# Whole value product of a pair of heads in the last of its four steps and none in the third

**Trace summary.** One profiled execution on the slowest core, in us unless ns is written; L12 is line 12 of the kernel. 1 busy time (PEld: TensorE's weight loads), 2 busy tenths in 40 slices (PEclk: granted clock), 3 DMA queues, 4 the chain that ended last, 5 costly groups with the idle time before them and its releaser, 6 DMA issues. The chain is left out here.

```text
span 2074.5 us, 41239 instructions
## 1 busy us (share of the span) xinstructions
PE 1905.4 (92%) x10484; PEld 1034.3 (50%) x10484; DVE 1496.0 (72%) x2434; ACT 1453.1 (70%) x3455; POOL 1318.8 (64%) x1517
## 2 busy tenths in 40 slices
PE   7799999999999999999999999999999999957395
PEld 2455454545455445454554555454555555525394
DVE  6677777777778687867777777777777877746475
ACT  4577778777777777777777777877777777723185
POOL 1567677676767675757676767666675767563453
PEclk9899999999999999999999999999999999978698
DMA  8477867687868676777777776878687767760243
GB/s 323 116 186 180 197 166 186 165 202 172 197 166 202 167 190 162 194 192 182 176 186 194 171 186 167 203 170 196 160 207 167 188 165 195 185 185 2 78 127 92
DMA packets 174706, 360.03 MB, mean 174 GB/s; under 512 B 41031, under 2 KB 82222, under 8 KB 173408
## 3 DMA queue, kind: packets, MB, share of 16 engines
q1 hardware_dynamic: 172064, 358.39, 69.6%
q0 software_dynamic: 2496, 0.33, 0.1%
HBM read 70.50 MB, written 18.19 MB: 43 GB/s over the span
## 5 line engine op out<-in xcount | busy, mean ns | idle before, releaser
L706 ACT ACTIVATE PR<-SB,MIN 128x512 f32<-128x512 f32 x1024 | 696.2, 687 | 370.2 <-DVE MIN L918 363.4
L918 DVE TENSOR_REDUCE MIN<-SB 128x2 f32<-128x1024 f32 x512 | 626.3, 1223 | 378.1 <-PE SB L1249 371.6
L518 POOL TENSOR_SCALAR PR<-PR,RC 128x512 f32<-128x512 f32 x770 | 526.1, 698 | 533.8 <-DVE RC L923 533.6
L934 DVE STREAM_TRANSPOSE TR<-PR 128x1024 f32<-128x1024 f32 x514 | 630.5, 1227 | 25.4 <-POOL PR L518 19.8
L1262 PE MATMUL PVB<-PT,VV 128*64 128x512 f32 x2080 | 506.5, 608 | 14.4 <-DMA PT<-TR 14.3
L1249 PE MATMUL SB<-KH,QH 64*128 64x512 f32 x1024 | 256.0, 496 | 36.7 <-ACT PR L706 33.6
L1194 PE MATMUL PJ<-HTC,WQKV 128*128 128x512 f32 x516 | 257.1, 620 | 13.1 <-DVE F L939 12.3
L1249 PEld LDWEIGHTS SB<-KH,QH 64*128 64x128 f32 x1024 | 95.5, 183 | 346.9 <-issue 209.8
L1262 PEld LDWEIGHTS PVB<-PT,VV 128*64 128x64 f32 x2080 | 128.6, 136 | 260.0 <-issue 259.9
L706 ACT ACTIVATION_READ_ACCUMULATOR PR<-SB,MIN 128x1 f32 x1024 | 205.8, 201 | 0.0
L1249 PE MATMUL SB<-KH,QL 64*128 64x512 f32 x1024 | 203.3, 393 | 0.0
(11 more groups left out here) (188 smaller groups left out, 2206.3 us busy)
## 6 DMA issues: line engine op xcount, KB each, us to landing
PT<-TR SPq DMA_DIRECT2D x2064, 128.0 KB, 2.4
KK<-keys_of_positions SPq DMA_DIRECT2D x131, 256.0 KB, 2.7
keys_of_positions<-PT SPq DMA_DIRECT2D x8, 1024.0 KB, 5.2
WQKV<-in SPq DMA_DIRECT2D x40, 192.0 KB, 3.6
PT<-in SPq DMA_DIRECT2D x23, 322.0 KB, 2.9
Y<-H SPq DMA_DIRECT2D x16, 256.0 KB, 2.8
WP<-in SPq DMA_DIRECT2D x15, 256.0 KB, 4.3
F<-expert_rows SPq DMA_DIRECT2D x23, 132.0 KB, 2.7
```

The source lines that it names most:

```text
L518: last = nc.gpsimd.tensor_scalar(pr, pr, RC[:, n % 4, h:h + 1], 1.0, ALU.mult, ALU.mult)
L706: nc.scalar.activation(PR[:, n % 4, h, :], SB[n % 2][:, h * 512:h * 512 + 512], ACT.Exp, bias=MIN[:, n % 4, h:h + 1], scale=-1.0, accum_ou ...
L918: v.tensor_reduce(MIN[:, n % 4, :], SB[n % 2][:, :].rearrange("p (h s) -> p h s", h=2), AX_X, ALU.min).then_inc(min_ok, 1)
L934: v.transpose(TR[:, p % 2, :, :, q, :].rearrange("p j a r -> p a j r"), PR[:, n % 4, :, :].rearrange("p h (k j r) -> p (h k) j r", k=KT, r ...
```

**Old kernel.**

- median of 3 runs: 2078.21 us (2077.49 to 2079.49)
- the profiled execution: 2076.35 us, its span 2074.5 us
- granted TensorE clock, mean: 0.972 of full speed
- TensorE busy: 1905.4 us, 92%
- VectorE busy: 1496.0 us, 72%
- ScalarE busy: 1453.1 us, 70%
- GpSimd busy: 1318.8 us, 64%
- DMA engines, mean share in 1300 to 1500 us: 0.75

**Computes.**

```python
qkv = h @ W_qkv[i]
q, k, val = jnp.split(qkv, 3, axis=-1)
...
kr = (r @ W_r[i]).reshape(s_len, H, DH)
AC = jnp.einsum('bqhd,bkhd->bhqk', q + u, k)
BD = jnp.einsum('bqhd,khd->bhqk', q + v, kr)
prob = jax.nn.softmax((AC + BD) * inv_sqrt_d, axis=-1)
vec = jnp.einsum('bhqk,bkhd->bqhd', prob, val).reshape(b, s_len, H * DH)
h = layer_norm(h + vec @ W_o[i], ln1_g[i], ln1_b[i])
ff = jax.nn.relu(h @ W_ff1[i] + b_ff1[i]) @ W_ff2[i] + b_ff2[i]
h = layer_norm(ff, ln2_g[i], ln2_b[i])
```

**Change tried.** The step q = 2 of a pair has no value product any more, and the step q = 3 has both halves, one after the other. All else, waits and signals within the halves too, is the same.

```diff
                 for n in range(STEPS):
                     p, q = divmod(n, KT)
                     scores(n, steps, loads, pairs)
-                    if q >= 2:
-                        values(p - 2, q - 2, pairs, moves)
+                    if q == 3:
+                        for half in range(2):
+                            values(p - 2, half, pairs, moves)
                     for key in FILLS_AT[n]:
```

**Predicted.** The prediction took the tensor engine to set the pace in the attention loop. Its terms, 11 + 18 - 8 - 7 = 14 us off 2078, gave 2064 us, with a range from 2045 to 2083 us.

**Effect.** New time over old: 0.9911, so faster.

The kernel takes 2059.09 us (median of 4 runs, 2057.9 to 2063.8), the one before in the same comparison 2078.32 us: a ratio of 0.9911 with a 95% interval of 0.9899 to 0.9924, 19.2 us or 0.9% faster. The span of the profiled execution went from 2074.5 to 2056.9 us. TensorE's busy time fell from 1905.4 to 1881.6 us with the same 10484 matrix instructions.

What follows compares the result with a forecast made beforehand.

Steps and rivals of the forecast that it cites:

- TensorE sets the pace: Attention loop: the tensor engine runs back to back, 1.13 us a score product and 1.86 us a value half.
- the joined halves: Value product: getting in and out, 0.14 us, falls away once a pair, 18 us saved over 128 pairs.
- the later start against the transfers: Value product starts 1.13 us later against its operand's transfers; waits of 14.3 us fall to about 3, saving 11 us.
- waits of the exponentials: Step 3's scores wait for step 1's exponentials, 0.06 us a pair, 8 us lost.
- the long step 3: Vector and scalar engines catch up in step 3; the next pair's operands hang on unmoved step 2; no size given.
- the first f1 product: Feed-forward product behind step 2's scores, once an item, waits 0.45 us for its operand's copy, 7 us over 16 items.

**Why the change made the kernel faster, and by more than was forecast.**

The main cause is that TensorE changes over less often between its two kinds of product. The scores are fp32r products on 64 rows of the array and all columns, the value product is fp32 on all rows and 64 columns. Two halves of the value product at different places take 1.87 us each, one behind the other 3.59: 0.15 us less in each of 128 pairs, 19 us. Two score products in a row take 2.11 in place of 2.25 us: some 0.15 us in the 80 pairs where no feed-forward product stands between them, 12 us. The proof is in the kernel that put the first half into the middle of step 3's scores, late but apart: with one round trip more in each pair it took 2090.27 us against 2059.09, and its step 3 5.01 against 4.65 us, with the waits for transfers unchanged (8.3 and 8.1 us). Three round trips more made step 3 5.75 us. So a round trip costs 0.36 us in that kernel, and the one that the change takes out of a pair gave 0.30, as the first part of a score product still takes 0.28 us behind another score product, where a later part takes 0.23.

The later start of the value product is a condition of this gain, more than a gain of its own. With the halves of one pair of the eight put back into steps 2 and 3 the waits for transfers in the trace went from 8.1 us to 18.7 us (pair 2) and 25.4 us (pair 3): in a faster loop the transfers land later against the steps, 2.09 us behind the start of step 2's scores in pair 3 where it was 0.89, and a half that is due 1.13 us behind that start waits. No kernel with the joins and the early start told the two apart: with the whole product in step 2 other waits took the time to 2186.29 us.

What it is in the change-over that costs isn't isolated by a run, as shape and number format change together between scores and values. The traces point to the shape: before the change the first-layer product f1 (fp32, the whole array) takes 0.95 us from start to start behind the output projection, which has its shape, and 1.06 behind the value product, which is fp32 too but has another. The Trainium skill, "TensorEngine Tiling (Array Packing)", Key Properties, says that changing the tiling mode, unlike changing the tile within one, drains the engine. The traces agree as far as they go, with 0.30 to 0.36 us a round trip; that a drain is what takes this time isn't shown.

Point by point, as the prediction had it:

- It said that TensorE sets the pace around the change. This held, except at the ends of pairs 3 and 7 of an item, where the next scores wait for other engines (1.1 and 1.0 us in most items of the trace of after).
- It counted 0.14 us a pair for the joined halves, 18 us. It measured 0.15, 19 us. This step was right in mechanism and size.
- It counted nothing for the two score products that now follow each other. This is the term it left out: 12 us. The trace of before would have shown it, in the same way as for the halves: the first part of a score product takes 0.34 us there and a later one 0.23.
- It counted 11 us for the later start against the transfers. The waits fell from 14.3 to 8.1 us, 6 us: this term was too large, as it took the transfers to land as early as before, and they slip in the faster loop. After the change each remaining wait is in the first item of a layer, where the weight loads are, and up to 2.3 us long.
- It counted 8 us of waits for the exponentials, 0.06 us in every pair (the rows give 0.05). The sum came out near by luck (9.6 us), the place didn't. The rows it read were of the last pair of an item (n = 30), where the exponentials of step 1 end 1.18 us behind the start of step 2's scores; in plain pairs it is 0.93, and the scores of step 3, due 1.04 us behind that start, follow without a wait. At n = 15 they start 0.6 to 0.7 us late in 14 of 16 items, of which the profile shows up to 0.53 as a wait. That wasn't a cost of its own: with the halves of pair 3 back in steps 2 and 3 the wait was gone and the time the same (2058.72 us).
- It said that the long step 3 gives the vector and scalar engines time to catch up and that the next pair's operands hang on step 2, which doesn't move. This step failed in pair 3. The residual's addition falls to VectorE in step n = 10, and with the scores of n = 11 now 1.04 us behind those of n = 10 the minimum of n = 11 waits for it. The backlog reaches the minimum of n = 12 (2.20 us behind its scores, before 1.71), the variance, and GpSimd's work, which from there runs without a gap to the low part of the queries of pair 4. From n = 14 to n = 16 it is 7.63 us in place of 7.17 in the median item; with the halves of pair 2 alone back in steps 2 and 3 it went back to 7.16. That loses some 0.5 us in most items and takes pair 3's joins with it. In pair 7 the same chain is shorter: there the second feed-forward product stands ahead of the value product now, the statistics fit into the long step 27 (the minimum of n = 28 starts 1.33 us behind its scores, before 1.70), and the pair is 0.58 us shorter where the joins give 0.3.
- It counted 7 us for the first f1 product, which waits for its operand. It starts 0.46 us late in each of 16 items (of which the profile shows 0.40 as a wait), 7 us. This step was right. With the halves of that pair alone back in steps 2 and 3 the kernel took 2056.04 us, 3 us less, with intervals that overlap.

The sum by the traces: 19 + 12 for the joins, 9 for the transfers (from scores to values the time above its median, which has the waits and the scores slowed behind them, was 17.2 us and is 8.6), less 10 at n = 15, 7 for f1 and 4 elsewhere, gives 19 us. Most of the 4 is product time at the lower granted clock behind waits: two value products of 5.28 us and a projection 1.7 us longer after, halves of 2.52 and 2.84 us before. The loop from its first to its last score product went from 1748.9 to 1727.9 us, 21 us, but 1.9 of these are a half that stood ahead of the last score product and stands behind it now; the rest, 19 us, is the gain. Behind the loop the trace of after is 2.7 us longer, of which the same 1.9 us; the remaining 0.8, and 0.7 us ahead of the loop, stay open. The forecast of 2064 us was 5 us too high: the 12 us that it left out outweigh what it gave too much to the transfers and too little to the smaller waits.

**What to carry to other kernels.**

Where TensorE sets the pace and products of different tile shapes take turns, count the changes of shape and price them from the trace, by the start-to-start time of a product next to its own kind and next to another; order the work so that equal kinds stand together. A regrouping makes one step short and another long: put the short one where the other engines have slack, and look for what small work falls into it. Before work is drawn earlier or a period shortened, read how far ahead of its use each transfer lands and how long the queue takes over a period's transfers, since waits that aren't there now can appear. Don't take a wait from the rows of one pair where the pairs differ: read it in a plain one too.

**What the runs showed of the hardware.**

- A round trip between the scores (64 rows, fp32r) and the value product (64 columns, fp32) cost 0.36 us at full clock; three cost 1.10 us.
- A wait of TensorE can cost more than its length. In the trace of after, a wait of 2.26 us ahead of a value product was followed by a granted clock of 0.50, the lower of the two levels (1.2 GHz), and the product took 5.28 us from start to start in place of 3.59. The windows of that stretch (busy us and instructions of PE, PEld, DVE, ACT and POOL, then granted clock, DMA share, GB/s):

```profile
956.00:958.00 2.00, 1.93 (x8) 0.83 (x10) 2.00 (x2) 0.00 (x0) 1.03 (x1) 0.72 0.43 140
958.00:960.00 2.00, 2.00 (x8) 0.78 (x6) 1.48 (x3) 1.69 (x5) 0.00 (x0) 0.50 0.97 278
960.00:962.00 2.00, 2.00 (x12) 0.74 (x10) 0.00 (x0) 1.51 (x3) 0.00 (x0) 0.93 0.96 215
```

  Another of 1.85 us was followed by a product of 5.28 us too, one of 1.88 us by one of 3.58. Before the change, halves behind waits of 2.45, 2.32 and 2.30 us took 2.52, 2.84 and 1.87 us. With the whole product in step 2, 14 of 16 waits of 2.1 to 2.3 us at n = 16 were followed by the lower level, and none of the 15 at n = 0, which were as long. The Trainium skill, "TensorE: Matmul & The Clock Gate", What's actually happening, says that a gate lets through a part of the clock's pulses by how busy the array has been of late. The fall to 0.50 behind the wait agrees.
